# Byte-wide probabilities, a three-head product on VectorE and output biases by matmul in a two-block transformer kernel

**Trace summary.** The page is one execution under the profiler, slowest core; times in us unless marked ns, Lnnn a source line. Parts: engine busy times, 40 slices in busy tenths (PEclk is TensorE's granted clock), DMA queues, the critical chain, the costliest instruction groups (busy, mean ns, idle before and its releaser), DMA issues.

```text
span 115.5 us, 2835 instructions; the slowest of 8 cores (115.0 to 115.5 us)
## 1 busy us (share of the span) xinstructions
PE 100.9 (87%) x874; PEld 67.2 (58%) x874; DVE 85.1 (74%) x261; ACT 86.3 (75%) x187; POOL 68.6 (59%) x128
## 2 busy tenths in 40 slices
PE   5978796998788799989898999989998999999691
PEld 2344343465344365647467896467866777869490
DVE  5678989999999989999988794914864668464211
ACT  2323698989989799988999987599289748795460
POOL 7540086889898988888888786353037041561300
PEclk9999999999999999999999999999999999999999
DMA  1539885000000000000000000000000000000100
GB/s 49 138 111 105 143 278 168 8 0 3 0 3 0 6 0 0 0 0 6 3 0 0 0 9 0 0 0 6 0 0 0 6 0 0 3 6 0 45 21 25
DMA packets 3660, 3.29 MB, mean 28 GB/s; under 512 B 523, under 2 KB 2879, under 8 KB 3647
## 3 DMA queue, kind: packets, MB, share of 16 engines
q1 hardware_dynamic: 3215, 2.85, 10.9%
q10 hardware_dynamic: 432, 0.28, 0.8%
HBM read 2.86 MB, written 0.26 MB: 27 GB/s over the span
## 4 chain that ended last, share of the span: by engine, by line
PE 49%; POOL 28%; issue 10%; ACT 7%; DVE 3%; POOLq 0%; ACTq 0%; DVEq 0%
POOL z_top L972 15%; POOL half_sums L965 9%; PE probsT L1425 7%; PE prelude L1532 7%; PE scores_or_hidden L1511 6%; PE probsT L1452 5%; PE scores_or_hidden L1394 5%; PE out L1490 4%; POOL rstd L936 3%; PE scores_or_hidden L1407 2%; PE prelude L1347 2%; POOL x L944 2%; PE scores_or_hidden L1513 2%; PE prelude L1359 2%; ACT exp L1263 2%
## 5 line engine op out<-in xcount | busy, mean ns | idle before, releaser
L965 POOL TENSOR_TENSOR half_sums<-exp 128x312 f32<-128x312 f32 (+1 forms) x24 | 23.6, 984 | 14.9 <-ACT exp L1263 14.5
L972 POOL TENSOR_SCALAR z_top<-exp,inv_sums_dw 128x128 f16<-128x128 f32 (+1 forms) x56 | 21.8, 390 | 4.4
L936 POOL TENSOR_TENSOR rstd<-mean_var,minus_half 128x1 f32<-128x1 f32 (+2 forms) x17 | 10.5, 616 | 16.0 <-DVE mean_var L1031 15.6
L1270 ACT ACTIVATE z_top<-exp,inv_sums_dw 128x128 f16<-128x128 f32 (+1 forms) x56 | 16.8, 374 | 0.8 <-DVE inv_sums_dw L1112 0.7
L1083 DVE TENSOR_REDUCE neg_max<-scores_or_hidden 128x8 f16<-128x1024 f32 (+1 forms) x16 | 15.8, 994 | 0.5 <-PE scores_or_hidden L1394 0.5
L1446 PE MATMUL probsT<-zeros 128*128 128x512 bf16 x46 | 14.9, 380 | 0.6 <-DVE z_intT L1128 0.6
L1263 ACT ACTIVATE exp<-scores_or_hidden,c_scores 128x1024 f32<-128x1024 f32 (+1 forms) x16 | 15.0, 939 | 0.5 <-issue 0.3
L1215 ACT ACTIVATE normedT<-prelude,columns 128x128 f32<-128x128 f32 (+2 forms) x17 | 8.3, 488 | 7.2 <-PE prelude L1347 7.0
L1288 ACT ACTIVATE expT<-probsT 77x512 f32<-77x512 f32 x16 | 9.0, 589 | 4.9 <-PE probsT L1425 3.3
L1433 PE MATMUL probsT<-ident,z_top 128*128 128x128 f16 (+1 forms) x128 | 11.7, 220 | 0.9 <-POOL z_top L972 0.5
L1394 PE MATMUL scores_or_hidden<-k_by_head,q 32*128 32x308 f32 (+2 forms) x64 | 10.5, 402 | 1.5 <-ACT exp L1263 0.5
(11 more groups left out here) (97 smaller groups left out, 215.6 us busy)
## 6 DMA issues: line engine op xcount, KB each, us to landing
w_att<-in_w_att SPq DMA_DIRECT2D x2, 256.0 KB, 6.2
ff_w<-in_ff_w SPq DMA_DIRECT2D x1, 512.0 KB, 9.0
mlp_w<-in_mlp_w SPq DMA_DIRECT2D x2, 256.0 KB, 9.8
rows<-in_rows SPq DMA_DIRECT2D x1, 320.0 KB, 7.2
w_att<-in_w_att ACTq DMA_DIRECT2D x1, 256.0 KB, 3.4
ff_w<-in_ff_w SPq DMA_DIRECT2D x1, 256.0 KB, 10.0
context<-in_context SPq DMA_DIRECT2D x1, 154.0 KB
x<-in_x SPq DMA_DIRECT2D x2, 64.0 KB, 3.1
```

The source lines that it names most:

```text
L936: pool.tensor_tensor(rstd[0:rows_, r, 0:n], mv[0:rows_, r, 0:n, 1], minus_half[0:rows_, 0:n], ALU.pow).then_inc(s_rstd, 1)
L965: pool.tensor_tensor(halves[:, u.k % 2, :, 0:ne // 2], e[:, :, 0:ne // 2], e[:, :, ne // 2:ne], ALU.add).then_inc(s_half, 1)
L972: last = pool.tensor_scalar(z[:, u.k % RING, h, 0:u.keys], E[u.layer > 0][:, u.k % RING, h, 0:u.keys], rr[:, u.k % 2, h:h + 1], TOP, ALU.m ...
L1270: last = act.activation(z[:, u.k % RING, h, 0:u.keys], E[u.layer > 0][:, u.k % RING, h, 0:u.keys], ACT.Copy, scale=rr[:, u.k % 2, h:h + 1] ...
```

**Starting point.**

- time, median of 3 runs: 117.67 us (117.59 to 117.87)
- the profiled execution: its own time, and its span: 117.39 us, 115.5 us
- busy share of the span: PE 87%, DVE 74%, ACT 75%, POOL 59%
- ScalarE's scaling of heads, 56 instructions: 16.8 us, mean 374 ns
- copies into v_int on VectorE, 4 instructions: 215 to 412 ns
- the first statistics of VectorE start: 4.42 us, straight after its memsets
- the warm-up matmuls on TensorE: 1.18 to 6.86 us

**Reference program.**

```python
def _fq(x, delta, zp, n_bits):
    xi = round(x / delta) + zp
    xq = jnp.clip(xi, 0.0, 2.0 ** n_bits - 1.0)
    return (xq - zp) * delta

# block 1: quantised attention, then cross-attention, then a gated feed-forward
def _attn(x, ctx, wq, wk, wv, wo, bo, dq, dk, dv, dw):
    q, k, v = heads(x @ wq), heads(ctx @ wk), heads(ctx @ wv)
    sim = jnp.einsum('bhid,bhjd->bhij', _fq(q, dq, 128.0, 8), _fq(k, dk, 128.0, 8)) * SCALE
    attn = jax.nn.softmax(sim, axis=-1)
    out = jnp.einsum('bhij,bhjd->bhid', _fq(attn, dw, 0.0, 8), _fq(v, dv, 128.0, 8))
    return merge(out) @ wo + bo
h1 = _ln(x);  x = _attn(h1, h1, a1...) + x
h2 = _ln(x);  x = _attn(h2, context, a2...) + x
a, g = split(_ln(x) @ ff_w1 + ff_b1);  x = a * gelu(g) @ ff_w2 + ff_b2 + x
# block 2: float attention on the layer-normed context, then a plain gelu layer
x = x + attention(_ln(x), _ln(context)) @ Wproj + bproj
x = x + gelu(_ln(x) @ W1 + b1) @ W2 + b2
```

**Patch.**

- The scaled probabilities are written as unsigned bytes into the low bytes of float16 words, which one memset on VectorE has preset to 1024 at the start; the word then reads 1024 + p. The offsets, the sign and the explicit limit at 255 go, with them the flip matmuls (eight) and the copies of the values.
- `NORM` gives VectorE three heads of each unit, in one product of the exponentials with the broadcast scale factors; ScalarE has two and GpSimd three, one by one as before.
- The output biases of `a1` and `a2` are added by a matmul of a first-row-of-ones matrix with the bias rows, ahead of the output projection in the same PSUM group; GpSimd's seven additions for them go.
- The four order lists are new; each stage has as many entries as before, except GpSimd's `bias` (9 for 16). The two `keep` of the last stage (48 and 49) move to earlier places.

```diff
--- before.py
+++ after.py
@@ -10,6 +10,7 @@
 BF16 = mybir.dt.bfloat16
 F16 = mybir.dt.float16
 I8 = mybir.dt.int8
+U8 = mybir.dt.uint8
 
 
 CORES = 8
@@ -26,14 +27,15 @@
 EPS = 1e-5
 HIDDEN = 4 * D
 CHUNKS = HIDDEN // P
-PMAX = 255.0
-
-TOP = 2047.0
+
+BASE = 1024.0
+
+BASES = 9.473556003354462e21
 
 QUARTER = 0.25
 RING = 3
 
-NORM = (((1, 4, 3), (1, 3, 4)), ((1, 4, 3), (1, 3, 4)))
+NORM = (((3, 2, 3), (3, 2, 3)), ((3, 2, 3), (3, 2, 3)))
 
 LAYERS = 3
 
...
 hidden f2.0.0 f2.0.1
 pv 23
 rT 11
-hidden f2.0.2 f2.0.3
-ffout f2.0.0
+hidden f2.0.2
+T f2.3
+hidden f2.0.3
 projout 11
-ffout f2.0.1 f2.0.2 f2.0.3
-T f2.3
-keep 48
+ffout f2.0.0 f2.0.1 f2.0.2 f2.0.3
+hidden f2.3.0
 T f2.2
-hidden f2.3.0 f2.3.1 f2.3.2 f2.3.3 f2.2.0
+hidden f2.3.1 f2.3.2 f2.3.3
 ffout f2.3.0 f2.3.1 f2.3.2 f2.3.3
-hidden f2.2.1 f2.2.2 f2.2.3
-keep 49
+hidden f2.2.0 f2.2.1 f2.2.2 f2.2.3
 ffout f2.2.0 f2.2.1 f2.2.2 f2.2.3"""
 
...
-half 0 1 2
-xp 0 1
-half 3
-xp 2
-bias a1.0
-half 4
-bias a1.1
-xp 3
+half 0 1
+xp 0
+half 2
+xp 1
+half 3 4
+xp 2 3
 rstd a2.0
 half 5
 xp 4
+half 6
 rstd c3
-half 6
 xp 5
-bias a1.2 a2.0
 half 7
+xp 6
 rstd a2.1
 half 8
-xp 6 7
+xp 7
+half 9
 rstd a2.2
...
@@ -657,7 +656,8 @@
 
 
 def adds_bias(j):
-    return j.kind != "c"
+
+    return j.kind == "f" or j.name == "a3"
 
 
 def projects(j):
@@ -807,10 +807,11 @@
         ident16 = sb("ident16", [P, P], F16)
         identb = sb("identb", [P, P], BF16)
         head_col = sb("head_of_channel", [P, QH])
-        full = sb("full", [P, P], BF16)
         zeros_b = sb("zeros", [P, 512], BF16)
+
+        first = sb("first_row", [P, P])
         minus_half = sb("minus_half", [P, B])
-        flip_c = sb("flip_c", [P, 1])
+        minus_base = sb("minus_base", [P, 1])
         warm = sb("warm", [P, 1])
         inv = sb("inv_deltas", [P, 8])
         c_scores = sb("c_scores", [P, 2])
@@ -828,8 +829,6 @@
         k3 = sb("k_float", [P, B * M])
         qs = [sb("q%d" % n, [P, B, P], F32 if n == 2 else BF16) for n in range(LAYERS)]
         kbd = [sb("k_by_head%d" % n, [P, B, QH, KEYS[n]], F32 if n == 2 else BF16) for n in range(LAYERS)]
-        vint = [sb("v_int%d" % n, [KEYS[n], B, D], BF16) for n in range(2)]
-
         vbd = [sb("v_by_head%d" % n, [KEYS[n], B * QH, 5 * 32], F32 if n == 2 else BF16) for n in range(LAYERS)]
 
 
@@ -837,7 +836,8 @@
         nmb = sb("neg_max_float", [P, 2, 3, 5], BF16)
 
         E = [sb("exp%d" % n, [P, RING, HU, n + n % 2]) for n in (P, M)]
-        z = sb("z_top", [P, RING, HU, P], F16)
+        z = sb("z_based", [P, RING, HU, P], F16)
+        z_low = z[:, :, :, :].bitcast(U8).rearrange("p r h (j two) -> p r h j two", two=2)
         halves = sb("half_sums", [P, 2, HU, P // 2])
         sm = sb("sums", [P, 2, HU])
         smf = sb("sums_float", [P, 2, H])
@@ -877,7 +877,7 @@
         s_half, s_sum, s_ri, s_rr, s_xd, s_xa, s_xp = map(sem, ("half", "sum", "ri", "rr", "xd", "xa", "xp"))
         s_pT, s_z, s_zd, s_pv, s_oT, s_out, s_res = map(sem, ("pT", "z", "zd", "pv", "oT", "outp", "res"))
         s_r16, s_rs, s_rT, s_rB, s_oN = map(sem, ("inv_sums_by_head", "inv_sums_by_channel", "rT", "rB", "oN"))
-        s_zeros, s_identb = sem("zeros"), sem("narrow_identities")
+        s_zeros, s_identb, s_first = sem("zeros"), sem("narrow_identities"), sem("first_row_cleared")
         s_h, s_gel, s_U, s_ffout, s_ffres, s_store = map(sem, ("h", "gel", "U", "ffout", "ffres", "store"))
 
         def transposes_read(u, j):
@@ -885,6 +885,14 @@
             j = 0 if u.quantised else j
             engine = out_engine(u, j)
             return {"act": s_z, "dve": s_zd}[engine], outs(u, j, engine)
+
+        def scaled(u, engine):
+
+            heads = heads_of(u, engine)
+            heads = slice(heads.start, heads.stop)
+            n = heads.stop - heads.start
+            return (z_low[:, u.k % RING, heads, 0:u.keys, 0], E[u.layer > 0][:, u.k % RING, heads, 0:u.keys],
+                    rr[:, u.k % 2, heads].unsqueeze(2).to_broadcast([P, n, u.keys]))
 
         def ring(job):
 
@@ -921,8 +929,7 @@
             pool.affine_select(out=ident[:, :], in_=ident[:, :], compare_op=ALU.not_equal, fill=1.0, base=0,
                                pattern=[[-1, P]], channel_multiplier=1).then_inc(s_built, 1)
             pool.memset(minus_half[:, :], -0.5)
-            pool.memset(flip_c[:, :], PMAX - TOP)
-            pool.memset(full[:, :], PMAX).then_inc(s_zero, 1)
+            pool.memset(minus_base[:, :], -BASE)
             pool.memset(E[1][:, :, :, M:M + 1], 0.0).then_inc(s_zero, 1)
             pool.memset(vbd[2][:, :, :].rearrange("j q e -> j (q e)"), 0.0).then_inc(s_zero, 1)
             pool.wait_ge(s_zero, 1)
@@ -958,7 +965,7 @@
                 pool.wait_ge(s_exp, u.k + 1)
                 if u.layer:
 
-                    pool.wait_ge(s_zero, 2)
+                    pool.wait_ge(s_zero, 1)
 
                 wait(pool, s_sum, u.k - 1)
                 e = E[u.layer > 0][:, u.k % RING, :, 0:ne]
@@ -969,8 +976,8 @@
 
                 pool.wait_ge(s_rr, quantised_to(u.k))
                 for h in heads_of(u, "pool"):
-                    last = pool.tensor_scalar(z[:, u.k % RING, h, 0:u.keys], E[u.layer > 0][:, u.k % RING, h, 0:u.keys],
-                                              rr[:, u.k % 2, h:h + 1], TOP, ALU.mult, ALU.add)
+                    last = pool.tensor_scalar(z_low[:, u.k % RING, h, 0:u.keys, 0], E[u.layer > 0][:, u.k % RING, h, 0:u.keys],
+                                              rr[:, u.k % 2, h:h + 1], None, ALU.mult)
                 last.then_inc(s_xp, 1)
 
             stages = {"rstd": rstd_of, "half": unit(half_sum), "xp": unit(normalise),
@@ -982,8 +989,12 @@
         def _(dve):
 
             dve.memset(zeros_b[:, :], 0.0).then_inc(s_zeros, 1)
+            dve.memset(z[:, :, :, :].rearrange("p r h j -> p (r h j)").bitcast(F32), BASES)
             dve.memset(stats9[:, :, :, 6:8], 0.0)
             dve.memset(stats9[:, :, :, 8:9], EPS * D)
+            dve.memset(first[:, :], 0.0).then_inc(s_first, 1)
+            dve.wait_ge(s_first, 1)
+            dve.memset(first[0:1, :], 1.0)
             dve.wait_ge(s_built, 1)
             dve.tensor_reduce(head_col[:, :], ident[:, :].rearrange("p (q h d) -> p h q d", q=4, h=QH),
                               AX.XY, ALU.add).then_inc(s_const, 1)
@@ -1069,12 +1080,10 @@
                 n, nb = KEYS[L], job.count
                 dve.wait_ge(s_yv, i)
                 v = yv[0:n, i % 2, 0:nb * D]
-                dve.tensor_copy(vint[L][:, job.of, :].rearrange("j b c -> j (b c)"), v)
-
                 dve.wait_ge(s_vzero, L + 1)
-                dve.tensor_scalar(
+                dve.tensor_copy(
                     vbd[L][:, QH * job.of.start:QH * job.of.stop, :].rearrange("j q (h e) -> j q h e", h=QH)[:, :, :, 0:DH],
-                    v.rearrange("j (q h d) -> j q h d", h=QH, d=DH), -1.0, None, ALU.mult).then_inc(s_v, 1)
+                    v.rearrange("j (q h d) -> j q h d", h=QH, d=DH)).then_inc(s_v, 1)
 
             def row_max(u):
 
@@ -1110,23 +1119,20 @@
                 wait(dve, s_xa, shares(u.k - 2, "act"))
                 wait(dve, s_xp, shares(u.k - 2, "pool"))
                 dve.tensor_scalar(rr[:, u.k % 2, :].rearrange("p (b h) -> p b h", h=QH), ri[:, u.k % 2, :, 0:QH],
-                                  inv[:, 4 * u.layer + 3:4 * u.layer + 4], -1.0, ALU.mult, ALU.mult).then_inc(s_rr, 1)
+                                  inv[:, 4 * u.layer + 3:4 * u.layer + 4], None, ALU.mult).then_inc(s_rr, 1)
 
             def normalise(u):
 
                 dve.wait_ge(s_rr, quantised_to(u.k))
-                for h in heads_of(u, "dve"):
-                    last = dve.tensor_scalar(z[:, u.k % RING, h, 0:u.keys], E[u.layer > 0][:, u.k % RING, h, 0:u.keys],
-                                             rr[:, u.k % 2, h:h + 1], TOP, ALU.mult, ALU.add)
-                last.then_inc(s_xd, 1)
+                dve.tensor_tensor(*scaled(u, "dve"), ALU.mult).then_inc(s_xd, 1)
 
             def clipped(u):
 
                 dve.wait_ge(s_pT, 2 * u.k + 2)
 
                 wait(dve, s_pv, u.k - 1)
-                dve.tensor_scalar(zT[0:u.keys, u.k % 2, :], pT16[u.k % 2][0:u.keys, :], TOP - PMAX, TOP,
-                                  ALU.max, ALU.subtract).then_inc(s_zd, 1)
+                dve.tensor_scalar(zT[0:u.keys, u.k % 2, :], pT16[u.k % 2][0:u.keys, :], -BASE, None,
+                                  ALU.add).then_inc(s_zd, 1)
 
             def float_reciprocals(u):
 
@@ -1152,7 +1158,8 @@
             def residual(u):
                 dve.wait_ge(s_out, u.tail + 1)
 
-                dve.wait_ge(s_bias, nth(u.q_job, adds_bias))
+                if not u.quantised:
+                    dve.wait_ge(s_bias, nth(u.q_job, adds_bias))
                 xb = x[:, u.b, :]
                 dve.tensor_tensor(xb, out_ps, xb, ALU.add).then_inc(s_res, 1)
 
@@ -1193,7 +1200,7 @@
             act.activation(identb[:, :], ident[:, :], ACT.Copy).then_inc(s_identb, 1)
```

(360 more changed lines are left out.)

38 lines of the change are left out of this document (18 added, 20 removed).

**Outcome.** The edit cost 3.7% of the run time.

The changed kernel takes 121.94 us (median of 6 runs, 121.7 to 123.14) beside 117.77 us for the kernel before: ratio 1.0372, 95% interval 1.0345 to 1.0399. The change made the kernel slower by 4.2 us.

A forecast was written before the change was run, and what follows sets the result against it. The quantised stage was taken to have two close limits, GpSimd carrying the chain and VectorE nearly as full. A 2.0 us gain there and 0.7 us lost at the start gave -1.3 us: 116.3 us, range 114.3 to 118.2 us.

The forecast's parts named there:

- 3.1 us off GpSimd for eight heads fewer: Quantised attentions: GpSimd's heads fall from 56 to 48 at a mean of 0.39 us each, 3.1 us off.
- Seven bias additions off GpSimd, 3.5 us: GpSimd loses seven bias additions, 0.45 us each and the double one more: another 3.5 us off.
- VectorE's product: Quantised attentions: three heads cost about 0.40 us (77 keys) and 0.56 us (128 keys), plus 2.3 us over sixteen units.
- The start: New memset of 1,536 words ahead of the first statistics costs some 1.35 us; about 0.7 us shows beside warm-up matmuls.
- The 2 us for the rest of the stage: Quantised attentions shrink by 2 us, not 6.6 us, as VectorE holds them to its idle time and blocked instructions.
- the later part: TensorE's later, TensorE-bound part was claimed to stay as it is.
- ScalarE's 9 us: Quantised attentions: ScalarE drops 24 heads, about 9 us, but was not the limit.
- The way to the other side that was named, 118.6 us: VectorE the real limit, its products delaying GpSimd's reads; start delay and added 1 us stay: 118.6 us; slower 0.23.

**Why the prediction was wrong.**

The forecast was 116.3 us, a gain of 1.3 us; the kernel took 121.94 us, a loss of 4.2 us. The main cause is one operand. The old GpSimd instruction multiplied a head by its factor and added 2047; the new one, with bytes, has nothing to add, and multiplies only. In that form it is slow: 628 ns a head on average in place of 390. With an addition of 0.0 put back and nothing else changed, a head took 428 ns (128 keys) or 391 ns (77 keys) and the kernel 116.76 us, 5.2 us less than the changed one (ratios to the kernel before 0.9949 and 1.0372). The loss of 4.2 us is that 5.2 us, and 1.1 us for the later start, less 2.1 us that the rest of the change gains.

**The step that failed: 3.1 us off GpSimd for eight heads fewer.** It priced the new instruction with the mean of the old one, as if fewer operations could not cost more. GpSimd's scaling rose from 21.8 to 29.4 us, plus 7.6 in place of minus 3.1. With the bias additions gone, GpSimd's work was to fall by 6.6 us, of which the forecast kept 2 us as gain, because VectorE was nearly as full. GpSimd's busy time rose by 4.5 us instead (68.6 to 73.1 us), and there was nothing to keep. That the instruction is longer, and not only its waits, shows in the two traces, where the shortest rose too. Before and after:

```profile
L972 POOL TENSOR_SCALAR z_top<-exp,inv_sums_dw x56: 334/372/793, 19.5 to 68.3; 128x128 f16<-128x128 f32 x28, 128x77 f16<-128x77 f32 x28
```

```profile
L979 POOL TENSOR_SCALAR z_based<-exp,inv_sums_dw x48: 477/601/1380, 18.3 to 72.5; 128x128 uint8<-128x128 f32 x24, 128x77 uint8<-128x77 f32 x24
```

334 ns became 477 ns at the least, 372 became 601 ns in the median. The chain, which had run through GpSimd, went on running there, and the stage between the first and the sixteenth exponential (that of the last quantised unit) grew from 47.1 to 51.4 us on the slowest core (to 50.8 us on a core at the full clock; with the addition of 0.0 it took 46.0 us).

**What the trace did not tell was which of two new properties was at fault.** The new instruction writes bytes in every second place and has a single operation. Putting float16 words back on GpSimd gave 118.55 us and looked like proof against the bytes, but it had brought the addition back as well. The kernel before with bytes on GpSimd and its addition kept took 116.36 us, 1.5 us less than with words, at 329 ns for the shortest. Bytes were never the cost.

**Seven bias additions off GpSimd, 3.5 us: right.** The additions of one batch fell from twelve to six at 453 ns, as before, and those of two batches from four to three at 0.73 us.

**VectorE's product: near in size for a free engine, too low beside a slow GpSimd.** The forecast was 0.40 us for 77 keys and 0.56 us for 128; with GpSimd fast it took 476 and 572 ns, a fifth more at 77 keys. In the changed kernel the larger one took 778 ns, because the two engines hold each other up. The groups of GpSimd and VectorE in the same stretch of the changed kernel (start, duration, instruction):

```profile
27.88 1.26 POOL L972 TENSOR_TENSOR half_sums<-exp 128x512 f32<-128x512 f32 x1 [1.61 <-ACT exp L1270]
29.12 3.81 POOL L979 TENSOR_SCALAR z_based<-exp,inv_sums_dw 128x128 uint8<-128x128 f32 x6
```

```profile
27.96 1.60 DVE L1127 TENSOR_TENSOR z_based<-exp,inv_sums_dw 128x384 uint8<-128x384 f32 x1
```

VectorE's product, some 0.55 us when free (as at 23.31 and 41.47 us of this trace), is issued at 27.96 us and ends at 29.56 us: it sits through GpSimd's half_sums, which ends at 29.14 us. The six heads behind it take 3.81 us on GpSimd; the same six took 2.11 us once the addition of 0.0 was in (a timeline of that run). The Trainium skill, "SBUF — State Buffer", section "SBUF: two separate sides", says that a VectorE instruction with two SBUF inputs and a GpSimd instruction that reads SBUF take a shared port pair in turn, each for a whole instruction; the trace agrees, with 1.60 us for a product of 0.55 us. A slower GpSimd also goes with longer work on VectorE: four key-splitting instructions of 256 elements took 562 ns each, and 383 ns with the addition.

**The start: right in kind, too small.** The preset is the memset of the words, 1.34 us on VectorE ahead of the first statistics. The forecast gave it 0.7 us, hiding the rest under the warm-up matmuls, whose end it read at 6.86 us. That is the slowest core's end; on the others they ended between 5.68 and 6.67 us. In the kernel before the first transposition started at 6.16 us on five of the eight cores and at 6.70 us on the slowest, in the changed kernel at 7.66 or 7.67 us on all: 1.5 us later on most cores, 1.0 us on the slowest. With the preset moved to GpSimd and nothing else changed the ratio fell from 1.0372 to 1.0256, 1.4 us; the first exponential moved by 1.4 us and the stage kept its 51.3 us. With the addition of 0.0 in as well, moving the preset took the median from 116.76 to 115.69 us, 1.1 us. Cores without late warm-up matmuls went from 113.8 to 112.4 us; on three others the matmuls ended at 6.9 to 7.0 us, after the first normalised tokens, and their span was 112.9 us. So the matmuls hide a part on some cores only. In the changed kernel itself they covered nothing: TensorE was through with them and stood idle for 1.56 us on the slowest core, waiting for the first normalised tokens.

**The 2 us for the rest of the stage: the size came out, the place did not.** With the addition of 0.0 and the preset on GpSimd together the kernel took 115.69 us, 2.1 us below the kernel before. But the forecast had all of it in the quantised stage and left the later part as it was. On cores that nothing held up, the stretch between the first and the sixteenth exponential shrank by 1.1 us (47.1 to 46.0), the span behind them by 1.6 us (55.1 to 53.5), and some 0.9 us were lost again outside the span: the device time lay 2.5 to 2.9 us above the slowest core's first to last instruction, where it had been 1.8 to 1.9 us. With the old order lists in the changed kernel 55.3 us were left behind the sixteenth exponential and the device time lay 1.8 to 2.0 us above the span in three of four runs, so both seem to come with the new orders. That the sum is near 2 us is in part luck, and the 2 us had not been worked out from rows. How much the bytes, the product and the bias matmuls bring each was not tried apart. The new orders did not cause the loss: with the old lists alone the changed kernel got no faster (ratio 1.0388, interval 1.032 to 1.0455).

**ScalarE's 9 us were 6.4.** Its busy time for scaling fell from 16.8 to 10.4 us. The forecast multiplied 24 heads by their mean of 374 ns, but 56 of these make 20.9 us, more than the 16.8 us for which the engine was busy: its instructions overlap. Nothing hung on it.

**The way to the other side that was named, 118.6 us, had another mechanism.** It put the loss on VectorE, as the real limit, with GpSimd held up by it. The blocking is there, but the engine that grew was GpSimd, and by its own instruction. Its sum is also too small for its own terms: a start of 0.7 to 1.35 us and 1 us more of VectorE's work on 117.7 us make 119.4 to 120.0 us.

What stays open: why the single-operation form is slow, and why bytes on GpSimd are 1.5 to 1.8 us faster than words (116.36 beside 117.9 us in the kernel before, 116.76 beside 118.55 us in the changed one), with the shortest instruction the same at 329 and 334 ns. VectorE was held up less beside bytes: its longest scaling of one head fell from 931 to 427 ns. No run here takes that apart.

**What to carry to other kernels.**

Price a new instruction form from a row of that very form; dropping an operation makes it another form, and on GpSimd a head cost 45% more at 77 keys and 65% more at 128. When a row's mean moves, look at its shortest: a longer shortest points to the instruction, an unchanged one to waiting; then test it, as one operand did here. When a start is to be hidden under other work, read that work's end on every core, not on the slowest alone. And before an experiment is taken as proof, count the things that its edit changes: "bytes back to words" changed two.
